# Experts of a decoder block: weighted activations in PSUM, and placed ahead of the next tile's up products from step 14 on

**Trace summary.** The page is one execution under the profiler, slowest core; times in us unless marked ns, Lnnn a source line. Parts: engine busy times, 40 slices in busy tenths (PEclk is TensorE's granted clock), DMA queues, the critical chain, the costliest instruction groups (busy, mean ns, idle before and its releaser), DMA issues.

```text
span 318.4 us, 4908 instructions; the slowest of 8 cores (315.3 to 318.7 us)
## 1 busy us (share of the span) xinstructions
PE 246.9 (78%) x1550; PEld 209.4 (66%) x1550; DVE 235.0 (74%) x597; ACT 186.6 (59%) x506; POOL 160.2 (50%) x180
## 2 busy tenths in 40 slices
PE   2379988374789978979986544949898999999992
PEld 1157655153777767867864423849898989889891
DVE  0457885897686989889888885765787777777754
ACT  1158795246598788787879410625565556565530
POOL 3181001357346675685473343354675777777711
PEclk9855999976699999999999955677999999999999
DMA  5906300229931445512003022053543555550000
GB/s 134 216 18 198 70 0 0 66 76 251 275 133 54 146 144 187 199 27 42 0 5 63 1 84 64 6 144 99 156 142 108 167 148 173 155 150 0 2 0 34
DMA packets 11273, 31.31 MB, mean 98 GB/s; under 512 B 2544, under 2 KB 4464, under 8 KB 10608
## 3 DMA queue, kind: packets, MB, share of 16 engines
q1 hardware_dynamic: 9952, 20.00, 21.9%
q0 software_dynamic: 1296, 11.01, 12.4%
HBM read 32.84 MB, written 0.26 MB: 104 GB/s over the span
## 4 chain that ended last, share of the span: by engine, by line
DVE 39%; PE 31%; ACT 12%; POOL 7%; issue 6%; DMA 3%; SPq 1%; POOLq 0%; DVEq 0%
DVE sb_e_hid_l L1393 7%; PE bank L1441 3%; PE bank L1443 3%; ACT sb_probs L258 3%; PE bank L1442 3%; POOL sb_b_probs L821 3%; PE bank L1095 3%; DMA sb_ctxT<-ctxT 3%; DVE sb_e_hid L1391 3%; ACT sb_e_hid_h L1310 3%; PE bank L1458 3%; DVE sb_b_magic L613 3%; DVE sb_b_st L932 3%; ACT sb_b_probs L892 2%; PE bank L1110 2%
## 5 line engine op out<-in xcount | busy, mean ns | idle before, releaser
L1252 POOL TENSOR_TENSOR sb_e_wl<-sb_e_raw,sb_e_wh 128x768 fp32r<-128x768 f32 x40 | 74.4, 1860 | 41.0 <-ACT sb_e_wh L1272 38.9
L1393 DVE TENSOR_TENSOR sb_e_hid_l<-sb_e_hid,sb_e_hid_h 128x256 fp32r<-128x256 f32 x40 | 44.8, 1119 | 19.4 <-ACT sb_e_hid_h L1310 19.4
L1441 PE MATMUL bank<-sb_x_h,sb_e_wh 128*128 128x256 f32 x160 | 47.0, 294 | 4.2 <-DVE sb_e_gated L1340 4.2
L1442 PE MATMUL bank<-sb_x_h,sb_e_wl 128*128 128x256 f32 x160 | 46.4, 290 | 0.0
L1443 PE MATMUL bank<-sb_x_l,sb_e_wh 128*128 128x256 f32 x160 | 46.3, 290 | 0.0
L1441 PEld LDWEIGHTS bank<-sb_x_h,sb_e_wh 128*128 128x128 f32 x160 | 32.1, 200 | 4.6 <-DVE sb_e_gated L1340 4.6
L1272 ACT ACTIVATE sb_e_wh<-sb_e_raw 128x768 fp32r<-128x768 f32 x40 | 33.4, 839 | 0.0
L1442 PEld LDWEIGHTS bank<-sb_x_h,sb_e_wl 128*128 128x128 f32 x160 | 32.0, 200 | 0.0
L1443 PEld LDWEIGHTS bank<-sb_x_l,sb_e_wh 128*128 128x128 f32 x160 | 31.9, 199 | 0.0
L1310 ACT ACTIVATE sb_e_hid_h<-sb_e_hid 128x256 fp32r<-128x256 f32 x40 | 16.8, 420 | 25.3 <-DVE sb_e_hid L1391 25.0
L821 POOL TENSOR_TENSOR sb_b_probs<-sb_b_probs,sb_b_precip 128x512 f32<-128x512 f32 x16 | 19.7, 1230 | 20.8 <-DVE sb_b_precip L955 20.8
(11 more groups left out here) (189 smaller groups left out, 672.0 us busy)
## 6 DMA issues: line engine op xcount, KB each, us to landing
sb_e_raw<-w_tiles SPq DMA_DIRECT2D x40, 384.0 KB, 3.2
sb_w<-w_pairs POOLq DMA_DIRECT2D x4, 1536.0 KB, 8.7
sb_sel<-sel POOLq DMA_DIRECT2D x1, 2560.0 KB, 11.8
sb_wc_raw<-wc_pairs SPq DMA_DIRECT2D x4, 512.0 KB, 5.3
sb_wp<-wproj_pairs POOLq DMA_DIRECT2D x4, 512.0 KB, 8.5
sb_w_qkv<-w_qkvT SPq DMA_DIRECT2D x1, 384.0 KB, 5.1
sb_xT<-xT SPq DMA_DIRECT2D x1, 256.0 KB, 3.1
sb_w_o<-w_oT SPq DMA_DIRECT2D x1, 256.0 KB, 6.0
```

Source lines behind the costliest of these rows:

```text
L1252: pool.tensor_tensor(w_l[k][:], e.raw[t % RAWS][:], w_h[k][:].bitcast(F32), ALU.subtract).then_inc(w_ready, 1)
L1393: dve.tensor_tensor(hid_l[d % 2][:], hid[d % 2][:], hid_h[d % 2][:].bitcast(F32), ALU.subtract).then_inc(h_low, 1)
L1441: pe.matmul(bank[:, 0:NT], w_h[k][:, col], e.x_h[:, c, :], start=(c == 0), stop=False)
L1442: pe.matmul(bank[:, 0:NT], w_l[k][:, col], e.x_h[:, c, :], start=False, stop=False)
```

**Timings so far.**

- time, median of 3 runs: 319.96 us (319.51 to 320.74)
- profiled execution: span of the slowest core: 318.7 us (page: 318.4), 1.3 us under the median time
- granted TensorE clock, mean of a core: 0.893 to 0.907, both dies 0.904
- busy over the span: PE / DVE / ACT / POOL: 78% / 74% / 59% / 50%
- expert stage: about 211 us to 313 us
- weight split on GpSimd (L1252): 40 x 1.86 us
- low half of the activations on VectorE (L1393): 40 x 1.12 us, idle before it 19.4 us
- high half on ScalarE (L1310): 40 x 0.42 us, idle before it 25.3 us
- a tile's weights, DMA: 384 KB, 3.2 us from issue to landing

**Task.**

```python
def _moe(x2d, Wg, Wu, Wd, cw):
    g = jnp.einsum('th,ehi->eti', x2d, Wg)
    u = jnp.einsum('th,ehi->eti', x2d, Wu)
    a = jax.nn.silu(g) * u * cw.T[:, :, None]
    return jnp.einsum('eti,eih->th', a, Wd)
...
w, sel = _routing(x, gate_w)          # softmax, top 4 of 32 experts, renormalised
cw_large = jnp.zeros((T, NUM_EXPERTS), x.dtype).at[rows, sel].add(w)
cw_small = jnp.zeros((T, NUM_CHUNK), x.dtype).at[rows, sel // GROUP].add(w)
large = _moe(x, Wg, Wu, Wd, cw_large)
small = _moe(x, cWg, cWu, cWd, cw_small)
return (large + SMALL_SCALE * small).reshape(B, S, H)
```

**Modification.** The two SBUF buffers of `hid` go; `hid` is written to the two halves of PSUM bank 2, which held the transposed routing weights before the first tile, and ScalarE and VectorE read it from there. In steps with t >= 13 (the 14th on) `weights`, `hid`, the high half and the low half of the earlier tile stand ahead of `up`, silu, the weight split and `gated` of tile t, on all three engines; in earlier steps the order is the old one. No operation is added or removed.

```diff
--- before.py
+++ after.py
@@ -1199,11 +1199,12 @@
 def stage_c(nc, a, sem, sb, banks, xres, stats, ident, norm, e, a_done, B):
 
     bank_x, bank_l, bank_w = (banks[0], banks[3]), banks[1], banks[2]
+    bank_hid = banks[2]
+    part = lambda d: slice(d % 2 * NT, (d % 2 + 1) * NT)
     bank_out, bank_c, bank_g, bank_u = banks[0:2], banks[3], banks[4:6], banks[6:8]
     w_h, w_l = ([sb(f"e_{n}{i}", [P, WTILE], F32R) for i in range(SPLITS)] for n in ("wh", "wl"))
     sg = [sb(f"e_sg{i}", [P, NT], F32) for i in range(2)]
     gated = [sb(f"e_gated{i}", [P, NT], F32) for i in range(GATED)]
-    hid = [sb(f"e_hid{i}", [P, NT], F32) for i in range(2)]
     hid_h, hid_l = ([sb(f"e_hid_{n}{i}", [P, NT], F32R) for i in range(2)] for n in "hl")
 
     gate_loaded, sel_loaded, w_loaded = sem("gate_loaded"), sem("sel_loaded"), [sem(f"e_loaded{i}") for i in range(RAWS)]
@@ -1240,6 +1241,7 @@
         return min(max(t + 1 - behind, 0), TILES)
 
     STEPS = TILES + 2
+    early = [t < 13 for t in range(STEPS)]
     hidden_in = [range(hidden_after(t - 1), hidden_after(t)) for t in range(STEPS)]
     summed_in = [range(0)] + hidden_in[:-1]
 
@@ -1292,22 +1294,30 @@
             act.activation(e.small["prob"][:, b, :], e.small["logit"][:, b, :], ACT.Exp, bias=e.negmax[:, b:b + 1],
                            accum_out=e.rowsum[:, b:b + 1])
         act.activation(e.small["key"][:], e.small["logit"][:], ACT.Exp, scale=-1.0).then_inc(exp_ready, 1)
+        def up(t):
+            act.wait_ge(g_ready, t + 1)
+            if t >= 2:
+                act.wait_ge(gated_ready, t - 1)
+            act.activation(sg[t % 2][:], bank_g[t % 2][:, 0:NT], ACT.Silu).then_inc(silu_ready, 1)
+            if t + AHEAD < TILES:
+                split(act, t + AHEAD)
+
+        def hidden_high(d):
+            if d == 0:
+                act.wait_ge(cwT_ready, 1)
+                act.activation(e.cwT[:], bank_w[:, 0:NT], ACT.Copy).then_inc(cwT_kept, 1)
+            act.wait_ge(hid_ready, d + 1)
+            if d >= 2:
+                act.wait_ge(tile_done, d - 1)
+            act.activation(hid_h[d % 2][:], bank_hid[:, part(d)], ACT.Copy).then_inc(h_high, 1)
+
         for t in range(STEPS):
-            if t < TILES:
-                act.wait_ge(g_ready, t + 1)
-                if t >= 2:
-                    act.wait_ge(gated_ready, t - 1)
-                act.activation(sg[t % 2][:], bank_g[t % 2][:, 0:NT], ACT.Silu).then_inc(silu_ready, 1)
-                if t + AHEAD < TILES:
-                    split(act, t + AHEAD)
+            if early[t]:
+                up(t)
             for d in hidden_in[t]:
-                if d == 0:
-                    act.wait_ge(cwT_ready, 1)
-                    act.activation(e.cwT[:], bank_w[:, 0:NT], ACT.Copy).then_inc(cwT_kept, 1)
-                act.wait_ge(hid_ready, d + 1)
-                if d >= 2:
-                    act.wait_ge(tile_done, d - 1)
-                act.activation(hid_h[d % 2][:], hid[d % 2][:], ACT.Copy).then_inc(h_high, 1)
+                hidden_high(d)
+            if not early[t] and t < TILES:
+                up(t)
 
     chains = {}
 
@@ -1382,15 +1392,20 @@
             enter_norm(dve, b)
             enter_low(dve, b)
         route()
+        def hidden(d):
+            dve.wait_ge(gated_ready, d + 1)
+            dve.wait_ge(c_ready, d + 1)
+            dve.tensor_tensor(bank_hid[:, part(d)], gated[d % GATED][:], bank_c[:, 0:NT], ALU.mult).then_inc(hid_ready, 1)
+            dve.wait_ge(h_high, d + 1)
+            dve.tensor_tensor(hid_l[d % 2][:], bank_hid[:, part(d)], hid_h[d % 2][:].bitcast(F32), ALU.subtract).then_inc(h_low, 1)
+
         for t in range(STEPS):
-            if 1 <= t < TILES:
+            if early[t] and t >= 1:
                 gate(t)
             for d in hidden_in[t]:
-                dve.wait_ge(gated_ready, d + 1)
-                dve.wait_ge(c_ready, d + 1)
-                dve.tensor_tensor(hid[d % 2][:], gated[d % GATED][:], bank_c[:, 0:NT], ALU.mult).then_inc(hid_ready, 1)
-                dve.wait_ge(h_high, d + 1)
-                dve.tensor_tensor(hid_l[d % 2][:], hid[d % 2][:], hid_h[d % 2][:].bitcast(F32), ALU.subtract).then_inc(h_low, 1)
+                hidden(d)
+            if not early[t] and t < TILES:
+                gate(t)
         for b in range(NB):
             x = xres[:, b, :]
             dve.wait_ge(sum_ready, b + 1)
```

**Outcome.** Run time went down by 2.9%.

The changed kernel takes 310.19 us (median of 4 runs, 309.55 to 311.49) against 319.74 us for the kernel before in the same runs: ratio 0.9714, 95% interval 0.9681 to 0.9747, so 9.55 us less. The spans of the profiled execution lie between 305.3 and 308.2 us by core, at a mean granted clock of 0.893 to 0.907, as before.

The account below looks back on a forecast made before the run. TensorE bounds the expert stage when fed, but in the steady part waits run through VectorE's subtraction. Terms of 8.2 and about 1.1 us sum to 9.3 off, 310.7; with 0.3 us allowed for late steps, 311.0, range 309.0 to 314.0.

Parts of the forecast that it names:

- The subtraction's 1.34 us is a collision with GpSimd's work: Expert stage: two SBUF operands collide with GpSimd's work; with a PSUM operand the subtraction takes about 0.42 us always.
- Tile after tile: Steady part of the expert stage: the chain of waits runs through the low-half subtraction, 1.34 us at every tile.
- 8.2 us from TensorE at 2.25 us a tile: Expert stage, 220.16 to 307.07: 35 tiles in 78.75 us instead of 86.91, which removes 8.2 us.
- The new order matters little, except 1.1 us at the end: New step order: matters little once the subtraction is short, but removes about 1.1 us at the end.
- The wait that the forecast named: End of the expert stage, 309.32 to 311.18: 1.86 us for six products of 0.12 us each; it goes.
- late steps: Allowance of 0.3 us for steps that start late after the early tiles.
- The slower case: VectorE's write to PSUM costs what the subtraction costs now: 2.6 us a tile against 2.48, 324 us; chance of slower 0.03.

**Why the prediction was right, and where a term was mis-sized.**

**Forecast 311.0 us (309.0 to 314.0), measured 310.2 us.** The main cause of the 9.55 us: VectorE's subtraction that makes the low half of the weighted activations read two operands in SBUF, and had to wait until the GpSimd instruction under way had ended. With one operand in PSUM it doesn't wait. With the weighted activations in PSUM alone, in the old order, the kernel took 310.2 us, as with both halves of the change. The subtraction fell from 1.28 us in the steady part to 0.425 us, and the tiles from one per 2.56 us to one per 2.25 us.

**The subtraction's 1.34 us is a collision with GpSimd's work.** Right, and the runs show it more sharply than it was said. "Tile after tile" was a misreading: in the steady part it took 1.33 and 1.25 us in turn, and the chain of waits ran through every second one. In the trace of before every subtraction that began during a GpSimd instruction ended 0.28 or 0.29 us after it, and took between 0.74 and 1.63 us accordingly; with GpSimd idle it took 0.42 or 0.43 us. With the GpSimd instruction cut into two of half the columns, everything in SBUF and the old order, it took 0.52 us on average and the kernel 308.6 us. The Trainium skill says in "SBUF — State Buffer", section "Who interferes with whom", that a VectorE instruction with two SBUF inputs contends with a GpSimd instruction that reads SBUF, and that the two share an exclusive lock: who comes first holds it for the whole instruction, and the other is blocked and not slowed. The traces agree: the end lies 0.28 us after GpSimd's, whatever the start, and neither the gating nor the weighting nor the new subtraction, which have an operand in PSUM, is held up. The gating and the new subtraction still write to SBUF, so it is the reading that counts. The other way round, a GpSimd instruction of half the columns took 1.20 us instead of 1.02 where the subtraction had got in ahead of it.

**8.2 us from TensorE at 2.25 us a tile.** Right: from tile 1 to tile 36 it was 78.46 us instead of 86.91, 8.45 us less, of which 6.8 us lie behind tile 13. The 2.25 us was read at the right place: at the end of the stage, where GpSimd has no more work, the old kernel ran as the new one does throughout. That 35 times this number gives the whole stretch is partly luck: where the lag of the hidden work changes, the first down products of neighbouring tiles stand 0.70 to 3.43 us apart, and the five such distances add up to 10.9 us, near 5 x 2.25.

**The new order matters little, except 1.1 us at the end.** The direction was right, this term was mis-sized. The wait that the forecast named did go: tile 38's down products follow tile 37's after 0.84 us instead of 1.86. But tile 39's then follow after 1.63 us instead of 1.24, so that it is 0.6 us and not 1.1: the last tile's weighting waits 0.42 us for its weights product, which stands behind tile 37's down products, and TensorE keeps a wait of 0.76 us before the last down products. And two losses stand against it. The three tiles around the changeover (9 to 12) take 5.6 us where PSUM alone takes 5.2, because a weights product waits for the earlier tile's weighting; for late steps there the forecast had allowed 0.3 us. And, not foreseen, in the steady part a tile takes 2.253 us instead of 2.240, 0.3 us over 25 tiles. The stage takes 85.4 us with the new order or without it. Where the 0.013 us a tile comes from is open. That the total came out so near has luck in it too: the 0.5 us by which this term was too large is about what the sum left out, since tile 1's down products follow tile 0's after 2.25 us instead of 2.76.

**That the order isn't worthless by itself was not seen.** With the weighted activations left in SBUF and only the order changed, the kernel took 313.7 us, 2% less than before: the subtraction is still held up (0.96 us on average), but the chain up to it (2.6 to 2.8 us) has 3.7 us until its down products instead of 2.4. The two halves of the change cure the same wait, and so don't add up.

**The slower case didn't come.** It was that the write to PSUM costs VectorE what the subtraction did. Writing the weighted activations to PSUM cost VectorE 0.43 us, against 0.41 us to SBUF, and ScalarE's copy of them from PSUM 0.385 us instead of 0.42 us.

**What to carry to other kernels.**

When one operation shows different durations for the same shape, put its end beside the ends of the other engines' instructions: a constant distance is a wait, not a cost of the operation. An operand in PSUM took VectorE's subtraction out of GpSimd's way at 0.02 us for the write, and cutting the GpSimd instruction in two took most of the wait away with no change of memory. Putting more work between the held-up operation and who needs it helped too, but here less (6.0 us, against 9.4 and 11.0). Two remedies for one wait are to be measured alone before they are added up, and a change of order in mid-loop has a changeover that costs something.

**What the runs showed that was not expected.**

- Cutting the GpSimd instruction gave the fastest kernel, 308.6 us, though its expert stage takes 0.8 us more than that of the changed kernel (86.2 against 85.4). Such waits stand ahead of that stage too, where the first weight splits run beside the end of the cross-attention and the routing. In the kernel before:

```profile
187.19 1.83 POOL L1252 TENSOR_TENSOR sb_e_wl<-sb_e_raw,sb_e_wh 128x768 fp32r<-128x768 f32 x1
187.24 1.93 DVE L173 TENSOR_SCALAR sb_xres<-sb_xres,sb_ln_mv,sb_ln_rstd 128x256 f32<-128x256 f32 x1 [1.02 <-POOL sb_ln_rstd L166]
...
204.07 1.92 DVE L1364 SCALAR_TENSOR_TENSOR sb_r_equal<-sb_r_count,sb_r_equal 128x64 f32<-128x64 f32 x1
206.03 0.42 DVE L1340 TENSOR_TENSOR sb_e_gated<-sb_e_sg,bank 128x256 f32<-128x256 f32 x1
206.37 1.43 DVE L1366 TENSOR_TENSOR sb_r_above<-sb_r_above,sb_r_equal 128x64 f32<-128x64 f32 x1
207.83 1.84 DVE L1367 TENSOR_TENSOR sb_r_prob<-sb_r_prob,sb_r_above 128x64 f32<-128x64 f32 x1
```

  Each ends at a fixed distance from a GpSimd split: 0.15 us after it for the first of them, 0.08 us for the three on 64 columns. With the splits in halves these four took 1.10, 1.08, 0.61 and 0.95 us. From the first weight split to the end of the routing it is 26.3 us instead of 29.1 (29.0 in the changed kernel; medians of the eight cores): 2.8 us less, against which stand the 0.8 us more in the expert stage. The 2.0 us that this leaves are near the 1.6 us between the two kernels' times. The gating in the midst of them, on four times the columns but with an operand in PSUM, took 0.42 us.
- Two operands in SBUF aren't the only case. The first of the four (L173) reads one 128x256 operand, and two numbers for each partition. And with the splits in halves a plain conversion of one small SBUF operand met a split that it had missed before:

```profile
210.42 0.19 DVE L1372 CAST sb_cw_high<-sb_r_prob 128x64 fp32r<-128x64 f32 x1
...
205.49 0.91 DVE L1374 CAST sb_cw_high<-sb_r_prob 128x64 fp32r<-128x64 f32 x1
```

  The upper row is of the kernel before, the lower of the one with the halves, where it ends 0.05 us after one of them.
- A short wait can cost more than itself. With the new order but the weighted activations in SBUF, TensorE idled for 0.80 and 1.03 us at the changeover. On one core its granted clock was then 0.50 (1.2 GHz) for 3.2 us with matmuls 0.21 us apart, where they stand 0.12 us apart at 1.00 (2.4 GHz), and tile 9 to tile 10 took 4.7 us. On another core idle times of 0.80 and 1.04 us left the clock up, and it took 3.5 us. Why one fell and the other didn't, the runs don't show.
